# An expert's weight pieces and the routing steps placed elsewhere in a gated cross-attention and mixture-of-experts block

**Profile.** The page is one execution under the profiler, slowest core; times in us unless marked ns, Lnnn a source line. Parts: engine busy times, 40 slices in busy tenths (PEclk is TensorE's granted clock), DMA queues, the critical chain, the costliest instruction groups (busy, mean ns, idle before and its releaser), DMA issues.

```text
span 176.2 us, 3537 instructions; the slowest of 8 cores (175.2 to 176.2 us)
## 1 busy us (share of the span) xinstructions
PE 168.3 (95%) x1320; PEld 142.8 (81%) x1320; DVE 106.9 (61%) x260; ACT 107.0 (61%) x233; POOL 73.7 (42%) x90
## 2 busy tenths in 40 slices
PE   6899999999999999999999899999979999999983
PEld 6768879967776777788677679769979999999982
DVE  0689753433756564345574773536599898985552
ACT  3174587465996597874565482646856876733440
POOL 2387857711899969996073341153300000000000
PEclk9999999999999999999999999999999999999999
DMA  4998430076001940000000000199996000000001
GB/s 122 222 275 327 111 136 0 0 222 280 6 2 48 292 166 4 0 0 0 4 0 0 0 6 0 44 280 308 285 326 272 0 4 0 0 4 0 2 2 52
DMA packets 3699, 16.74 MB, mean 95 GB/s; under 512 B 552, under 2 KB 1000, under 8 KB 2914
## 3 DMA queue, kind: packets, MB, share of 16 engines
q1 hardware_dynamic: 3672, 16.50, 29.9%
q10 hardware_dynamic: 10, 0.02, 0.1%
HBM read 16.29 MB, written 0.23 MB: 94 GB/s over the span
## 4 chain that ended last, share of the span: by engine, by line
PE 74%; ACT 7%; DVE 5%; POOL 5%; issue 4%; DMA 3%; POOLq 1%; DVEq 0%
PE bank L418 15%; PE bank L420 14%; PE bank L419 14%; PE bank L554 6%; PE bank L597 6%; PE bank L571 6%; PE bank L470 3%; PE bank L479 3%; PE bank L462 3%; DMA ctx_raw<-in_ctx 3%; POOL w_l L1441 2%; ACT prob L851 1%; POOL wo_l L1384 1%; ACT w_h L879 1%; PE bank L433 1%
## 5 line engine op out<-in xcount | busy, mean ns | idle before, releaser
L1095 DVE TENSOR_REDUCE nmax<-bank 112x1 f32<-112x487 f32 x32 | 19.8, 659 | 21.1 <-PE bank L554 21.1
L1404 POOL TENSOR_SCALAR prob<-prob,rinv 112x487 f32<-112x487 f32 x32 | 21.6, 686 | 24.3 <-DVE rinv L1102 24.3
L851 ACT ACTIVATE prob<-bank,nmax 112x487 f32<-112x487 f32 x32 | 21.0, 662 | 11.7 <-DVE nmax L1095 11.6
L419 PE MATMUL bank<-xnT_h,w_l 128*128 128x224 f32 (+1 forms) x94 | 25.7, 273 | 0.0
L418 PE MATMUL bank<-xnT_h,w_h 128*128 128x224 f32 (+1 forms) x94 | 25.7, 273 | 0.0
L420 PE MATMUL bank<-xnT_l,w_h 128*128 128x224 f32 (+1 forms) x94 | 25.7, 273 | 0.0
L1441 POOL TENSOR_TENSOR w_l<-raw,w_h 128x360 fp32r<-128x360 f32 x24 | 22.4, 958 | 5.4 <-ACT w_h L879 5.3
L989 ACT ACTIVATE sl<-bank 128x224 f32<-128x224 f32 (+1 forms) x26 | 9.2, 356 | 18.0 <-PE bank L420 17.8
L420 PEld LDWEIGHTS bank<-xnT_l,w_h 128*128 128x128 f32 (+1 forms) x94 | 17.9, 190 | 0.0
L419 PEld LDWEIGHTS bank<-xnT_h,w_l 128*128 128x128 f32 (+1 forms) x94 | 17.8, 189 | 0.0
L418 PEld LDWEIGHTS bank<-xnT_h,w_h 128*128 128x128 f32 (+1 forms) x94 | 17.8, 189 | 0.0
(11 more groups left out here) (142 smaller groups left out, 413.4 us busy)
## 6 DMA issues: line engine op xcount, KB each, us to landing
raw<-in_experts SPq DMA_DIRECT2D x5, 1392.0 KB, 8.9
raw<-in_experts SPq DMA_DIRECT2D x5, 768.0 KB, 10.8
wq<-in_wq SPq DMA_DIRECT2D x1, 1024.0 KB, 10.3
raw<-in_wv SPq DMA_DIRECT2D x2, 512.0 KB, 11.0
raw<-in_wo SPq DMA_DIRECT2D x2, 512.0 KB, 5.6
raw<-in_wk SPq DMA_DIRECT2D x3, 256.0 KB, 6.7
ctx_raw<-in_ctx SPq DMA_DIRECT2D x2, 360.0 KB
raw<-in_wk_first SPq DMA_DIRECT2D x1, 288.0 KB, 4.6
```

Source lines behind the costliest of these rows:

```text
L419: pe.matmul(out_ap, s_lo, m_hi, start=False, stop=False)
L851: act.activation(prob[:, n % 4, 0:SK], score_banks(b, j)[u][0:L, 0:SK], ACT.Exp, bias=nmax[:, n:n + 1], accum_out=rsum[:, n:n + 1]).then_i ...
L1095: dve.tensor_reduce(nmax[:, n:n + 1], score_banks(b, j)[u][0:L, 0:SK], AX.X, ALU.max, negate=True).then_inc(maxed, 1)
L1404: pool.tensor_scalar(prob[:, n % 4, 0:SK], prob[:, n % 4, 0:SK], rinv[:, n:n + 1], 1.0, ALU.mult, ALU.mult).then_inc(normed, 1)
```

**Old kernel.**

| what, in the trace of the slowest core | us |
|---|---|
| PE busy; DVE; ACT; POOL | 168.3 (95%); 106.9; 107.0; 73.7 |
| POOL in turns 1 and 2: softmax scaling of pair 2, begin and length | 48.40, 1.34 |
| then the expert piece | 49.88, 1.87 |
| then the second half of Wo's rest | 51.71, 2.38 |
| the sums that the scaling of pair 3 needs, inverted by DVE, last one begins | 51.79 |
| POOL after the last piece of the loop: scaling of pair 1 of batch 1, begin and length | 82.32, 1.35 |
| PE turns the rows of pair 1 of batch 1, begin | 85.58 |
| ACT rounds piece 4 of expert 0, then rounds the tokens of batch 1, begins | 113.89, 114.58 |
| PE turns the tokens of batch 1, begin and length | 114.10, 0.41 |
| PE, the routing product of batch 1, begin and length | 118.66, 0.47 |
| DVE, row product of batch 1, begin and length | 118.54, 0.69 |
| DVE, rest of the turned units of batch 0, begin and length; POOL's memset ahead of the power | 119.44, 0.62; 120.28, 0.29 |
| PE, first matmul of tile 5 (it needs that rest) | 120.72 |
| DVE, routing steps 0 and 1, begin; step 11, begin; next hidden unit, begin | 123.06, 123.27; 127.56; 127.70 |
| POOL, the power, begin and length | 123.52, 1.66 |

**Computes.**

```python
xn = layernorm(ctx) * ln1_w + ln1_b;  ln = layernorm(layernorm(x)) * ln2_w + ln2_b
q = ln @ Wq;  k, v = split(concat([xn, ln]) @ Wkv)             # 16 heads of 64
x = x + tanh(g_xattn) * (softmax(q k^T / 8) v) @ Wo
xf = layernorm(x)
scores = softmax(xf @ gate_w.T);  topk_w, topk_idx = top_k(scores, 2)
comb = one_hot(topk_idx) * topk_w / (topk_w.sum() + 1e-20)
y = sum_e comb[e] * (silu(xf @ eg[e].T) * (xf @ eu[e].T)) @ ed[e].T
y = y + silu(xf @ sg.T) * (xf @ su.T) @ sd.T                    # the shared expert, "expert 0"
x = x + tanh(g_ffn) * y
```

**Patch.** Turn 1 of the first loop (the second turn) has no expert piece; pieces 0 to 3 of expert 1 come one turn later, and the last turn has two pieces in place of one. Behind the loops, ACT rounds the tokens of batch 1 ahead of piece 4 of expert 0. DVE runs routing steps 0 and 1 between `multiply_rows(1)` and `token_units_lo(0)`; steps 2 to 11 stay where all twelve were.

```diff
-        EARLY = [[], [(1, 0)], [(1, 1)], [(1, 2)], [(1, 3), (1, 4)], [(1, 5), (0, 0)],
-                 [(0, 1), (0, 2)], [(0, 3)]]
+        EARLY = [[], [], [(1, 0)], [(1, 1)], [(1, 2), (1, 3)], [(1, 4), (1, 5)],
+                 [(0, 0), (0, 1)], [(0, 2), (0, 3)]]
...
             silu_rows(0)
+            tokens_hi(1)
             early_expert_hi(0, IN_LOOP)
-            tokens_hi(1)
             silu_rows(1)
...
             multiply_rows(0)
             multiply_rows(1)
+            for i in range(2):
+                route_step(i)
             token_units_lo(0)
...
                 if n == MT:
                     units_lo(n - 1)
-                    for i in range(ROUTED):
+                    for i in range(2, ROUTED):
                         route_step(i)
```

**Effect.** The kernel now needs 1.4% less time.

The changed kernel took 175.65 us (175.44 to 175.99), the kernel before on the same chip 178.12 us (177.87 to 178.29): a ratio of 0.9864, 95% interval 0.9844 to 0.9884, by which it is 2.4 us faster. The profiled execution took 175.58 us; its cores span 172.8 to 173.8 us at a granted clock of 0.998 to 1.000, as before. PE is busy 166.7 us of the slowest core's 173.8 us (96%), DVE 106.8, ACT 106.8, POOL 73.8.

The account below looks back on a forecast made before the run. PE was taken to bound the kernel nearly everywhere (168.3 of 176.2 us busy). Closed holes of 0.60 + 0.05 + about 1.3 = 1.95 us, taken from 178.17, gave 176.2 us, range 175.8 to 176.9.

Parts of the forecast that it names:

- The first loop's hole of 0.60 us: First loop, turn 3 on PE: without the piece POOL scales pair 3 about 1.9 us earlier, closing the 0.60 us hole.
- The second piece in the last turn: First loop's last turn: 1.88 us more on POOL, next scaling ends near 84.2, PE wants it at 85.6; cost nothing.
- The tokens' new order: Tokens of batch 1: rounding began at 114.58, transposes ended only near 114.5, so at most 0.1 us gained.
- The power ends before DVE reaches step 2: Routing: power ends near 122.3, before DVE reaches step 2 at 123.1; step 11 ends about 2.2 us earlier.
- The early steps: Routing steps 0 and 1 push the rest of batch 0's units to about 120.3, still ahead of tile 5 at 120.7.
- PE's holes: Behind the routing on PE: holes of 0.79 and 0.30 us go, begin to begin 0.95 and 0.46; about 1.3 us summed.
- Nothing behind 131 us: After 131 us PE is full, so nothing there is likely to take back the 1.95 us gain.

**Why the prediction was wrong in size, and right in mechanism.**

The forecast was 176.2 us with a range of 175.8 to 176.9; measured were 175.65 us, 2.4 us faster where 1.95 was forecast. The main cause of the gain is the power (e to the scores) of the routing softmax on POOL. It needs the row maximum and its subtraction, DVE's routing steps 0 and 1, and ran between them and step 2 with DVE idle behind it for 1.84 us; the two steps themselves took 0.4 us there. DVE's list then reached the hidden units and their rests late, and PE stood in front of three down products. With steps 0 and 1 placed earlier the power ran beside other DVE work, and PE lost none of that: 1.77 us of the 2.40 us that the cores gained, measured inside each core from its first key projection to its end. With only the routing steps split the kernel took 176.57 us (ratio 0.9905). With the changed kernel's power delayed again by 3.2 us and the two steps staying early, PE lost 2.10 us inside the cores, more than the split had gained (178.15 us). The rest of the gain, 0.6 us, is that of the expert pieces placed later on POOL in the first loop.

Point by point:

- *The first loop's hole of 0.60 us closes, because POOL scales pair 3 in time.* Right. With the new table of expert pieces alone, POOL reached the scaling of pair 3 at PE's need and turn 3 came 4.02 us after turn 2 in place of 4.62; that gave 0.62 us inside each core (177.67 us, ratio 0.9965), and moving only POOL's half of the pieces gave 0.59 us (177.71 us), so ACT's half had no part in it.
- *The second piece in the last turn costs nothing.* Right. The table alone lost nothing from its last turn on. The prediction looked at POOL alone, though. What made the scaling behind the piece later was ACT, which rounds two pieces in that turn: its copies and exponentials, and the sums that the scaling waits for, came 0.7 us later against PE, and the scaling ended 1.2 us ahead of PE's need in place of 1.9.
- *The tokens' new order gives at most 0.1 us.* Right: 0.03 us, which is less than the cores differ, between two kernels of which one has that order and the routing's split besides the same table. The transposes of those tokens had just ended (114.51 us) where ACT's rounding stood before (114.58).
- *The power ends before DVE reaches step 2, step 11 ends 2.2 us earlier.* Right. Step 11 went from 127.56 to 124.52 us, 3.04 us, of which 0.70 us came from ahead of it: 2.3 us.
- *The early steps don't hold up tile 5.* Right, but the push of some 0.2 us that the prediction gave them did not come: the rest of the turned units, which tile 5 needs, began 1.27 us ahead of tile 5's first matmul and ended 0.65 us ahead of it, in the kernel before 1.28 and 0.66 us. DVE had stood idle for 0.20 us there, waiting for ACT, and the steps filled that time.
- *PE's holes are worth about 1.3 us.* Wrong, and this is the step that failed: the term was mis-sized, 1.77 us were measured. The prediction worked out 0.95 and 0.46 us, which is 1.41, and then put 1.3 in the sum with no reason given. It counted two holes where there were three products with a late operand, and it stopped counting at the first matmul behind a hole. By the matmul begins of the kernel before, the three products begin 1.06, 0.57 and 0.18 us after their predecessors where 0.11 is usual (0.95, 0.46 and 0.07 us), and each is followed after 0.21 in place of 0.12 us (0.09 each, 0.27 together). That makes 1.75 us, against 1.77 measured. So of the 0.47 us missing from the term, 0.11 are the rounding down, 0.07 the third product and 0.27 the matmuls behind the three.
- *Nothing behind 131 us takes it back.* Right. The difference stays from there to the end, and PE's last down products have the same wait of 0.5 us in both kernels.

The three terms add up to 0.62 + 0.03 + 1.77 = 2.42 us against 2.40 us inside the cores. The interval of the whole times (2.1 to 2.8 us) is wider, as the first key projection begins between 9.5 and 11.1 us after the start over the cores of all the runs.

The range was too narrow at its lower end, because it was set around a term that was too small. The begins of all three late products and of the matmul behind each, all in the trace of the kernel before, would have given 0.60 + 0.05 + 1.75 = 2.40 us and 175.8 us.

**What to carry to other kernels.**

Where a short serial chain crosses engines in the middle of a full loop, start the half that feeds the slow remote step as soon as its operand exists, behind work that has slack, and leave the rest where it is: the remote step (1.66 us here) then costs nothing. What the chain's own small steps cost (0.4 us here) depends on the slack that is left: PE lost what DVE was late, less 0.1 us, once DVE no longer waited for PE. Price a hole of a pipelined engine by the begins of its instructions, through to the second one behind the hole, and look for smaller holes further on, as the late engine catches up over several tiles. Where an engine feeds two consumers from one list, put the work that has slack behind the work that the next turn needs.

**What the runs showed of the hardware.**

- A late operand costs PE more than the delay of the matmul that waits for it. In the kernel before, the first matmul behind a hole lasted 0.37 us in place of 0.28, and the next one began 0.21 us after it in place of 0.12 us; this came back in each of the three places, and in the delayed runs too (0.20 to 0.22 us). The Trainium skill says, in "TensorE: Matmul & The Clock Gate", section "Step-by-step: what each phase is for", that in a stream the drain of one matmul, about 128 cycles, overlaps the fill of the next. An estimate by that page is that an interrupted stream pays 53 ns more at 2.4 GHz; the trace agrees that it pays, but shows 0.09 us, and the measured figure is the one to use. What makes up those 0.09 us was not taken apart by a run. The mean granted clock was 0.997 or more on every core of these runs, and 1.00 in the stretch of the three products, the upper of its two levels, so the longer matmul is not a slower clock.
- The stretch from a core's first key projection to its last instruction of DVE repeats to about 0.1 us in the kernels before and after over the 8 cores, while the point at which the first key projection could begin spread from 9.5 to 11.1 us over all the runs. It is no law: with the routing steps split alone, two cores took 0.3 and 0.6 us longer in the first part of the stretch, and the median of the 8 cores was what stayed. The slowest core's whole time carries the spread of the start, which is larger than the first loop's gain. With the power delayed by 1.6 us in the changed kernel, the whole time (176.65 us, ratio 0.9910) reads as 0.8 us lost against the changed kernel's ratio of 0.9864, while the stretch inside the cores shows 0.53 us (161.48 against 160.95 us).
